# Attention scores: four PSUM banks for the first pass, three for the shifted pass, heads alternating S T T S

## The edit

The first pass gets four banks and the shifted pass three. A score matmul, a shifted matmul, a maximum and an exp each take and free one bank; before, the matmuls and exps went by the pair. An exp is therefore 512 wide where it was 1024 wide. Within a step TensorE now issues the odd jobs, then score head 0, shifted head 1, shifted head 0, score head 1, and then one half of the columns of the weighted values, where it did all columns in every second step. The weighted values and what hangs on them come up to two steps later. The very first projections use other banks.

```diff
+PV_LAG = 4
-RING = 3
+RING = 4
+T_BANKS = 3
...
-        t_ps = ps("t_ps", [P, 2, 2, SEQ])
+        t_ps = ps("t_ps", [P, T_BANKS, SEQ])
...
-                if step >= 2:
-                    pe.wait_ge(p_ready, step - 1)
-                for h in range(2):
-                    rows = slice(HALF * h, HALF * h + QK_ROWS)
-                    mm = pe.matmul(t_ps[:, step % 2, h, :], qk_slot[rows, m % SLOTS, 1, u, P * c:P * c + P],
-                                   qk_slot[rows, m % SLOTS, 0, u, :], start=True, stop=True)
-                mm.then_inc(t_full, 1)
...
+                if n >= T_BANKS:
+                    pe.wait_ge(p_ready, n - T_BANKS + 1)
+                rows = slice(HALF * h, HALF * h + QK_ROWS)
+                pe.matmul(t_ps[:, n % T_BANKS, :], qk_slot[rows, m % SLOTS, 1, u, P * c:P * c + P],
+                          qk_slot[rows, m % SLOTS, 0, u, :], start=True, stop=True).then_inc(t_full, 1)
...
+            def scores(step, h):
...
+                rows = slice(HALF * h, HALF * h + TERM_ROWS)
+                pe.matmul(r_ps[:, ring_bank("score"), :], qk_slot[rows, m % SLOTS, 0, u, P * c:P * c + P],
+                          qk_slot[rows, m % SLOTS, 1, u, :], start=True, stop=True).then_inc(s_full, 1)
...
+                cols = slice(SEQ // 2 * half, SEQ // 2 * half + SEQ // 2)
                 for j in range(GH):
-                    mm = pe.matmul(o_ps[32 * j:32 * j + 32, :], v_slot[:, m % V_SLOTS, c, j, :],
-                                   probs[:, c, j // 2, j % 2, :],
-                                   start=(c == 0 and m % 2 == 0), stop=(c == TILES - 1 and m % 2 == 1))
-                mm.then_inc(pv_done, 1)
+                    mm = pe.matmul(o_ps[32 * j:32 * j + 32, cols], v_slot[:, m % V_SLOTS, c, j, :],
+                                   probs[:, c, j // 2, j % 2, cols],
+                                   start=(c == 0 and m % 2 == 0 and half == 0),
+                                   stop=(c == TILES - 1 and m % 2 == 1 and half == 1))
+                if half == 1:
+                    mm.then_inc(pv_done, 1)
...
+                ahead, now = score_step(at), shifted_step(at)
+                if ahead is not None:
+                    scores(ahead, 0)
+                if now is not None:
+                    shifted_scores(now, 1)
+                    shifted_scores(now, 0)
+                if ahead is not None:
+                    scores(ahead, 1)
+                chunk, half = divmod(at - PV_LAG, 2)
+                if 0 <= chunk < STAGES * TILES:
+                    weighted_values(*divmod(chunk, TILES), half)
...
-                act.activation(probs[:, c, u, :, :], t_ps[:, step % 2, :, :], ACT.Exp, scale=SCALE).then_inc(p_ready, 1)
+                act.activation(probs[:, c, u, h, :], t_ps[:, n % T_BANKS, :], ACT.Exp, scale=SCALE).then_inc(p_ready, 1)
...
-                dve.wait_ge(s_full, step + 1)
                 for h in range(2):
+                    dve.wait_ge(s_full, 2 * step + h + 1)
```

More of the change, by code:

```diff
@@ L88, in out_at @@
 def out_at(at, half):
-    return batch_at(at, 6 + half, 4)
+    return batch_at(at, 6 + half, 6)
 def ring_uses():
@@ L96, in ring_uses @@
         here = []
-        if score_step(at) is not None:
-            here += ["score", "score"]
         if query_at(at) is not None or key_at(at) is not None:
@@ L106, in ring_uses @@
             here.append("out")
+        if score_step(at) is not None:
+            here += ["score", "score"]
         for kind in here:
@@ L287, in gather @@
                 if m >= SLOTS:
-                    sp.wait_ge(t_full, (m - SLOTS + 1) * STEPS)
+                    sp.wait_ge(t_full, (m - SLOTS + 1) * 2 * STEPS)
                 for side in range(2):
@@ L332, in _ @@
                     gather(m)
-                if (m := stage_at(at, 1, 3)) is not None and m % 2 == 1:
+                if (m := stage_at(at, 1, 5)) is not None and m % 2 == 1:
                     j, b = m // 2, m // GROUPS
@@ L341, in _ @@
                         .then_inc(o_out_done[j % 2], 16)
-                if (b := batch_at(at, 4, 6)) is not None:
+                if (b := batch_at(at, 5, 0)) is not None:
                     for n in range(2):
@@ L352, in _ @@
                         .then_inc(att_in_done, 16)
-                if (b := batch_at(at, 5, 3)) is not None:
+                if (b := batch_at(at, 5, 5)) is not None:
                     sp.wait_ge(rcp_ready, b + 1)
@@ L359, in _ @@
                         .then_inc(rcp_out_done, 16)
-                if (b := batch_at(at, 5, 5)) is not None:
+                if (b := batch_at(at, 5, 7)) is not None:
                     sp.wait_ge(rcp_out_done, (b + 1) * 16)
@@ L368, in _ @@
                     if b >= 2:
-                        sp.wait_ge(s_full, (b - 1) * GROUPS * STEPS)
+                        sp.wait_ge(s_full, (b - 1) * GROUPS * 2 * STEPS)
                     spread(b)
-                if (b := batch_at(at, 8, 6)) is not None:
+                if (b := batch_at(at, 9, 0)) is not None:
                     sp.wait_ge(norm, (b + 1) * NORM_STEPS)
@@ L388, in _ @@
             uses = iter(range(len(RING_KINDS)))
+            t_uses = iter(range(STAGES * STEPS * 2))
             read = {"score": s_read, "qk": qk_read, "value": v_read, "maxima": maxima_read, "out": z_read}
@@ L397, in ring_bank, with shifted_scores @@
                 return n % RING
-            def shifted_scores(step):
+            def shifted_scores(step, h):
                 m, k = stage_of(step)
                 c, u = divmod(k, PAIRS)
+                n = next(t_uses)
                 if k == 0:
                     pe.wait_ge(mrow_done[m % 2], (m // 2 + 1) * 32)
-                if step >= 2:
-                    pe.wait_ge(p_ready, step - 1)
-                for h in range(2):
-                    rows = slice(HALF * h, HALF * h + QK_ROWS)
-                    mm = pe.matmul(t_ps[:, step % 2, h, :], qk_slot[rows, m % SLOTS, 1, u, P * c:P * c + P],
-                                   qk_slot[rows, m % SLOTS, 0, u, :], start=True, stop=True)
-                mm.then_inc(t_full, 1)
-            def score_pair(step):
+                if n >= T_BANKS:
[4 more added lines that the diff above has]
+            def scores(step, h):
                 m, k = stage_of(step)
@@ L416, in score_pair @@
                     pe.wait_ge(gather_done[m % SLOTS], (m // SLOTS + 1) * 64)
[L417 to L431, removed]
-                for j in range(GH):
-                    mm = pe.matmul(o_ps[32 * j:32 * j + 32, :], v_slot[:, m % V_SLOTS, c, j, :],
-                                   probs[:, c, j // 2, j % 2, :],
-                                   start=(c == 0 and m % 2 == 0), stop=(c == TILES - 1 and m % 2 == 1))
-                mm.then_inc(pv_done, 1)
+                rows = slice(HALF * h, HALF * h + TERM_ROWS)
@@ new lines, in scores, with weighted_values @@
+                pe.matmul(r_ps[:, ring_bank("score"), :], qk_slot[rows, m % SLOTS, 0, u, P * c:P * c + P],
+                          qk_slot[rows, m % SLOTS, 1, u, :], start=True, stop=True).then_inc(s_full, 1)
+            def weighted_values(m, c, half):
+                if half == 0:
+                    if c == 0:
+                        pe.wait_ge(v_staged, m + 1)
+                        if m == 0:
+                            pe.wait_ge(w_read, 3)
+                        if m % 2 == 0 and m:
+                            pe.wait_ge(o_read, m // 2)
+                    pe.wait_ge(p_ready, (m * TILES + c + 1) * GH)
+                cols = slice(SEQ // 2 * half, SEQ // 2 * half + SEQ // 2)
+                for j in range(GH):
+                    mm = pe.matmul(o_ps[32 * j:32 * j + 32, cols], v_slot[:, m % V_SLOTS, c, j, :],
[4 more added lines that the diff above has]
+                    mm.then_inc(pv_done, 1)
@@ L471, in _ @@
                 pe.wait_ge(w_in[side], 16)
-                pe.matmul(t_ps[:, side, 0, :], w[:, :], x_all[:, 0, :], start=True, stop=True).then_inc(first_full, 1)
+                pe.matmul(r_ps[:, 2 * side, :], w[:, :], x_all[:, 0, :], start=True, stop=True).then_inc(first_full, 1)
                 for half in range(2):
-                    mm = pe.matmul(t_ps[HALF * half:HALF * half + HALF, side, 1, :],
+                    mm = pe.matmul(r_ps[HALF * half:HALF * half + HALF, 2 * side + 1, :],
                                    w[:, HALF - HALF * half:P - HALF * half], x_all[:, 0, :], start=True, stop=True)
@@ L482, in _ @@
             for at in range(FIRST, LAST):
[L483 to L493, removed]
                 if (b := query_at(at)) is not None:
@@ L523, in _, with exp @@
                 ring_banks("qk"), ring_banks("value"), ring_banks("maxima"), ring_banks("out")
-            def exp(step):
+            t_uses = iter(range(STAGES * STEPS * 2))
+            def exp(step, h):
                 m, k = stage_of(step)
                 c, u = divmod(k, PAIRS)
-                act.wait_ge(t_full, step + 1)
```

(29 more changed lines are left out.)

## What the kernel has to compute

```
xq, xk = rope(x @ wq.T), rope(x @ wk.T);  xv = x @ wv.T      # (16, 512, 16, 8)
probs = softmax(einsum('bqhd,bkhd->bhqk', xq, xk) / sqrt(8))
x = layernorm(x + einsum('bhqk,bkhd->bqhd', probs, xv).reshape(16, 512, 128) @ wo.T)
return layernorm(x + x @ sign(weight).T)
```

## The kernel as it stood

| | us |
|---|---|
| time, median of 3 runs | 908.63 (907.1 to 909.17) |
| profiled execution: its time | 907.98 |
| its span | 906.1 |
| TensorE (PE) busy | 704.3 (78%) |
| VectorE (DVE) busy | 690.2 (76%) |
| ScalarE (ACT) busy | 569.5 (63%) |
| GpSimd (POOL) busy | 389.6 (43%) |
| VectorE, maxima of the scores, 1024 times | 656.4 |
| ScalarE, exps of 1024 values, 512 times | 510.7 |
| TensorE, weighted values, 2048 records | 273.6 |

### Its profile

One profiled execution on the slowest core, in us unless ns is written; L12 is line 12 of the kernel. 1 busy time (PEld: TensorE's weight loads), 2 busy tenths in 40 slices (PEclk: granted clock), 3 DMA queues, 4 the chain that ended last, 5 costly groups with the idle time before them and its releaser, 6 DMA issues.

```text
span 906.1 us, 13986 instructions
## 1 busy us (share of the span) xinstructions
PE 704.3 (78%) x4622; PEld 207.1 (23%) x4622; DVE 690.2 (76%) x1100; ACT 569.5 (63%) x690; POOL 389.6 (43%) x676
## 2 busy tenths in 40 slices
PE   3568787888788887878888788878888788778772
PEld 1212122222222222222222222222222222212121
DVE  3577888888888788878888888888888888888600
ACT  0026676676767676766667667676667676666760
POOL 3245245463625445372635546362544537211222
PEclk8559999999999999999999999999999999999996
DMA  5432434252534435243444525153443424331101
GB/s 179 128 94 71 129 94 140 74 153 57 128 118 120 141 86 152 76 119 104 109 141 105 157 69 155 56 130 114 120 141 86 152 68 111 113 92 48 51 32 42
DMA packets 78934, 96.48 MB, mean 106 GB/s; under 512 B 15632, under 2 KB 50192, under 8 KB 78864
## 3 DMA queue, kind: packets, MB, share of 16 engines
q1 hardware_dynamic: 78864, 95.59, 37.6%
HBM read 47.58 MB, written 39.32 MB: 96 GB/s over the span
## 4 chain that ended last, share of the span: by engine, by line
PE 65%; DVE 21%; issue 8%; DMA 2%; SPq 2%; ACT 1%; POOL 1%; POOLq 0%; DVEq 0%; ACTq 0%
PE o_ps L433 26%; DVE neg_max L610 19%; PE r_ps L420 17%; PE t_ps L408 10%; PE r_ps L464 4%; PE r_ps L465 3%; PE r_ps L442 3%; PE r_ps L447 1%; DMA den<-o_scr 1%; SPq L291 1%; ACT probs L531 1%; DMA qk_slot<-qk_scr 0%; SPq L318 0%; DMA qk_scr<-parts 0%; DVE den_rcp L626 0%
## 5 line engine op out<-in xcount | busy, mean ns | idle before, releaser
L610 DVE TENSOR_REDUCE neg_max<-r_ps 128x1 f32<-128x512 f32 x1024 | 656.4, 685 | 159.7 <-PE r_ps L420 140.0
L531 ACT ACTIVATE probs<-t_ps 128x1024 f32<-128x1024 f32 x512 | 510.7, 1023 | 184.4 <-PE t_ps L408 184.1
L420 PE MATMUL r_ps<-qk_slot 48*128 48x512 bf16 x1024 | 203.0, 389 | 173.5 <-DVE neg_max L610 155.0
L433 PE MATMUL o_ps<-probs,v_slot 128*32 128x512 f32 x2048 | 273.6, 606 | 0.8 <-ACT probs L531 0.7
L408 PE MATMUL t_ps<-qk_slot 51*128 51x512 bf16 x1024 | 199.2, 386 | 1.3 <-ACT probs L531 1.2
L690 POOL CAST max_parts<-neg_max 128x16 bf16<-128x16 f32 x64 | 12.6, 196 | 251.5 <-DVE neg_max L610 251.2
L420 PEld LDWEIGHTS r_ps<-qk_slot 48*128 48x128 bf16 x1024 | 56.8, 94 | 266.8 <-DVE neg_max L610 242.6
L408 PEld LDWEIGHTS t_ps<-qk_slot 51*128 51x128 bf16 x1024 | 49.4, 93 | 268.3 <-ACT probs L531 147.8
L670 POOL TENSOR_TENSOR rope_b<-qk_swap,cos_sin 128x512 f32<-128x512 f32 x30 | 38.0, 1268 | 61.0 <-DMA qk_swap<-qk_raw 61.0
L433 PEld LDWEIGHTS o_ps<-probs,v_slot 128*32 128x32 f32 x2048 | 40.3, 108 | 65.9 <-issue 64.3
L464 PE MATMUL r_ps<-w_att,att_n 128*128 128x256 f32 x128 | 42.5, 414 | 14.1 <-POOL att_n L736 14.1
(11 more groups left out here) (67 smaller groups left out, 357.1 us busy)
## 6 DMA issues: line engine op xcount, KB each, us to landing
qk_slot<-qk_scr SPq DMA_DIRECT2D x256, 128.0 KB, 3.3
qk_scr<-parts SPq DMA_DIRECT2D x32, 384.0 KB, 3.1
qk_scr<-parts SPq DMA_DIRECT2D x32, 256.0 KB, 3.2
o_scr<-o_sum SPq DMA_DIRECT2D x32, 256.0 KB, 2.0
qk_swap<-qk_raw SPq DMA_DIRECT2D x30, 256.0 KB, 3.5
x_all<-x_t SPq DMA_DIRECT2D x16, 256.0 KB, 3.7
qk_scr<-parts SPq DMA_DIRECT2D x32, 128.0 KB, 3.1
att<-o_scr SPq DMA_DIRECT2D x16, 256.0 KB
```

The costliest lines, as they stand in the source:

```text
L420: mm = pe.matmul(r_ps[:, banks[h], :], qk_slot[rows, m % SLOTS, 0, u, P * c:P * c + P], qk_slot[rows, m % SLOTS, 1, u, :], start=True, sto ...
L433: mm = pe.matmul(o_ps[32 * j:32 * j + 32, :], v_slot[:, m % V_SLOTS, c, j, :], probs[:, c, j // 2, j % 2, :], start=(c == 0 and m % 2 == 0 ...
L531: act.activation(probs[:, c, u, :, :], t_ps[:, step % 2, :, :], ACT.Exp, scale=SCALE).then_inc(p_ready, 1)
L610: dve.tensor_reduce(neg_max[:, m % 3, h, u, c:c + 1], r_ps[:, next(score_banks), :], AX.X, ALU.max, negate=True).then_inc(s_read, 1)
```

## Measured

Faster: a run takes 13.3% less time than it did.

The changed kernel takes 786.91 us (786.64 to 788.22, four runs) against 908.51 us: 0.8666 of the time before, with a 95% interval of 0.8651 to 0.8681. That is 121.6 us less, where 72 us had been forecast.

A forecast was written before the change was run, and what follows sets the result against it. TensorE was taken to bound the kernel: a step falls from about 1.59 to 1.45 us, and 512 steps times 0.14 us is 72 us off 908.6, head and tail unchanged. Forecast 836 us, range 805 to 874.

The forecast's parts named there:

- Both waits: Per 100 us, VectorE's maxima idled 15.7 us for TensorE's scores, those scores 17.0 us for VectorE; most should go.
- TensorE becomes the limit: In the steady steps, TensorE at about 1.40 us a step exceeds VectorE at 1.30 and ScalarE at about 1.24.
- About 1.40 us a step for TensorE, and with some remaining stalls I expect 1.45: TensorE's work per step rises from 1.31 to about 1.40 us; with some stalls a step takes 1.45 us.
- The two added terms: Per step on TensorE: 0.09 us for the halved weighted values' repeated start-up, plus some remaining stalls, up to 1.45 us.
- ScalarE goes from 1.09 to about 1.24 us a step, still under the others: ScalarE's exps: two 512-wide ones should take about 1.17 us a step against 1.02 for the wide one.
- The rival: S-T-T-S order with single waits loses half the matmul overlap: TensorE +0.22 us a step, 924 us; chance of slower 0.10.

## Review

### Why the prediction was right in direction and too small

**The main cause of the outcome.** TensorE hardly waits any more for the engines that empty its banks. Before, its score matmuls stood idle 155.0 us for VectorE's maxima; after, 0.3 us, and its shifted matmuls 0.2 us for ScalarE's exps. The starts of the matmuls show more than the idle columns, since the record of one matmul can cover the wait of the next. Where nothing holds them, the two score and two shifted matmuls of a step take 0.54 us up to a block of weighted values, and 0.44 us up to the next four; what they take beyond that is counted here as late starts. From the first exp to the last, late starts came to about 0.36 us a step before and 0.04 after, while TensorE's own work rose from 1.23 to 1.32 us. Together that is the fall from 1.595 to 1.366 us a step.

The gain builds up in three pieces that were run one on top of the other: taking and freeing banks singly, with exps half as wide, brought 27 us (908.5 to 881.5; late starts 0.32 us a step); giving the scores a fourth bank at the cost of a shifted one brought 52 us more (to 829.1; 0.23); the even step order with halved weighted values brought the last 42 us (to 786.9; 0.04). In this order the fourth score bank is the largest piece, but the pieces overlap. Taken back alone in the finished kernel it costs 38 us, and the halving of the weighted values costs 46; the halving alone, in the kernel before, brought 35. The bank needs the halves beside it. With the banks changed alone TensorE stood idle 35.4 us for exps, and with only the halving undone 69.5 us: there two steps follow each other without weighted values between them, and four shifted matmuls meet three banks. Within the last 42 us, the order S T T S (score, shifted, shifted, score) is worth 14 us when it alone is undone; moving the odd jobs first and the later weighted values were not undone singly, and their share is open.

**"Both waits lie on the path that sets the end, and most of them should go."** Right: of TensorE's late starts 0.04 of 0.36 us a step stayed, and VectorE's idle time before its maxima fell from 159.7 to 73.3 us.

**"TensorE becomes the limit."** The profile supports it: in a 100 us stretch TensorE has records in 99.06 us and VectorE in 90.80, and TensorE's own work, by its starts, is 1.32 of the 1.366 us a step. VectorE is close behind: the chain of work that ended last still runs through its maxima for 15% of the span. No run shortens TensorE's work without bringing waits back, so how soon VectorE would take over is open.

**"About 1.40 us a step for TensorE, and with some remaining stalls I expect 1.45."** This is the step that failed, in its first term. The sum was 1.31 us of work before, taken from TensorE's busy share, plus 0.09 us for halving the weighted values and 0.05 us for stalls. The average step took 1.366 us, and by the starts in the traces the three terms are 1.23, 0.09 and 0.04. The busy share had counted as work 0.08 us a step in which TensorE was already waiting. A record lasts until its matmul has ended, while the next matmul can start sooner: a whole block of weighted values has a record of 1.07 us and holds TensorE for 1.00, a score pair 0.39 and 0.32. So when TensorE then stood waiting, the first part of each wait lay under a record.

The two added terms were sized about right, though the prediction had no rows for either, so that much was luck. Two half blocks of 0.57 us against one of 1.00 make 0.07 us a step; the rest of the 0.09 is that the next start after a score matmul comes 0.31 us later when weighted values follow and 0.22 us later when a shifted matmul does, and the former now happens in every step. With the halving alone in the kernel before, TensorE's own work rose by the same 0.09 us. All in all the step shrank by 0.23 us and not 0.14, 117 us instead of 72, with some 4 us more from head and tail.

Of TensorE's busy share the Trainium skill (Perfetto Trace Analysis, Identifying the Most-Contended Engine) says that it is a poor measure of how close a kernel is to its limit, because matmuls are pipelined. These runs agree: with the bank counts alone put back to three and four, TensorE was busy 98.17 of 100 us, nearly as in the full change (99.06), and yet took 1.435 us a step against 1.366.

**"ScalarE goes from 1.09 to about 1.24 us a step, still under the others."** Right in kind, too high in size: 512 pairs of exps took 548.1 us of busy time against 510.7, so 0.07 us more a step where 0.15 was added. Eight exps in a row took 4.28 us, one every 0.53 us, though each lasts 0.60; the duration of a single instruction was used as if none overlapped. The Trainium skill (ScalarE: Activation LUTs, What ACT_TABLE_LOAD costs) states an overlap of about 93 ns between activations back to back; here it was about 72 ns (598 less 526). TensorE's shifted matmuls stood idle only 0.2 us for these exps.

**The rival, that the order S T T S loses the overlap of paired matmuls.** It did not happen in most steps: in 355 of 398, four matmuls of 0.39 us each still fit in 0.54 us. It happens where a bank comes late: with the bank counts alone put back to three and four, a score matmul that waited 0.31 us for VectorE ran by itself, and its step took 0.90 us for the same four.

### What to carry to other kernels

When two engines take turns waiting for each other's buffers although neither is full, add up the bare work of the busiest one from the starts in the timeline, not from its busy share, which here took 0.08 us of waiting a step for work; if buffers are deepened and the blocks evened out, that sum can nearly be reached (1.32 us of work in a step of 1.366). A buffer moved from one queue to another moves the wait with it, so look at once for what evens out the demand on the poorer queue. And a late buffer can also cost by tearing apart matmuls that would have overlapped, which shows as busy time and not as idle.

### What the runs showed of the hardware

The same 1024 maxima took 656.4 us of VectorE's busy time before and 621.5 after. Twelve in a row took 7.26 us, one every 0.60 us, though each lasts 0.68: instructions that find their data ready start before the one ahead has ended in the records. VectorE's busy time per step is therefore not a fixed need: 1.30 us before became 1.25 (90.80 us for 72.5 steps), while the overlap of the maxima's records grew from 45 us (1024 times 0.685 less 656.4) to 73 us in the whole run.
